# GpSimd's fills and weight parts held back until VectorE has routed or rounded, and the first steps of the recurrent layer reordered

**Profiler page.** How to read it: one execution, slowest core, us unless ns; L and a number is a source line. 1 busy time by engine, 2 the same in 40 slices (tenths; PEclk the granted TensorE clock), 3 DMA queues, 4 the chain that set the end, 5 groups by cost and what they waited for, 6 DMA issues and landing times.

```text
span 817.4 us, 13128 instructions
## 1 busy us (share of the span) xinstructions
PE 687.7 (84%) x4898; PEld 441.8 (54%) x4898; DVE 515.8 (63%) x1252; ACT 455.2 (56%) x633; POOL 236.1 (29%) x389
## 2 busy tenths in 40 slices
PE   4798575599998999997887866829899999969898
PEld 4674353488683444443566634516344444459886
DVE  5585758855366867773576556694686768463661
ACT  3586637366423888885124465531288988844430
POOL 6106213233411111012540342234010233175910
PEclk9857678599996999998899685969699999989999
DMA  9920002200004000000020000000310011023201
GB/s 227 371 75 2 1 1 64 55 1 2 0 1 133 1 2 2 2 2 2 0 92 1 1 1 1 0 0 1 132 49 2 2 46 47 2 70 97 104 1 52
DMA packets 19463, 33.62 MB, mean 41 GB/s; under 512 B 3152, under 2 KB 12904, under 8 KB 19144
## 3 DMA queue, kind: packets, MB, share of 16 engines
q1 hardware_dynamic: 19400, 32.78, 12.7%
HBM read 31.73 MB, written 1.05 MB: 40 GB/s over the span
## 4 chain that ended last, share of the span: by engine, by line
PE 71%; DVE 14%; ACT 7%; POOL 5%; issue 3%; DVEq 0%; POOLq 0%; ACTq 0%
PE ps L897 7%; PE ps L945 7%; PE ps L913 7%; PE ps L807 5%; PE ps L1073 5%; PE ps L887 4%; PE ps L925 4%; PE ps L757 4%; PE ps L1099 3%; PE ps L849 3%; PE ps L1017 3%; PE ps L740 2%; PE ps L624 1%; PE ps L597 1%; POOL p L2129 1%
## 5 line engine op out<-in xcount | busy, mean ns | idle before, releaser
L1902 DVE CUSTOM_DVE_ANT_0 junk<-ps,mask_q 128x512 bf16<-128x512 f32 x256 | 166.6, 688 | 60.6 <-PE ps L897 59.9
L1431 ACT ACTIVATE px<-ps 128x1024 f32<-128x1024 f32 x128 | 130.6, 1021 | 22.0 <-PE ps L925 16.4
L897 PE MATMUL ps<-kx,qt 50*128 50x512 f32 x256 | 103.0, 483 | 5.6 <-DVE qst L1902 4.1
L925 PE MATMUL ps<-qm,kx 50*128 50x512 f32 x256 | 95.4, 469 | 0.4 <-ACT ps L1147 0.4
L945 PE MATMUL ps<-px,vx 128*32 128x256 f32 x1024 | 79.1, 384 | 1.2 <-ACT px L1431 1.2
L897 PEld LDWEIGHTS ps<-kx,qt 50*128 50x128 f32 x256 | 44.3, 194 | 51.1 <-DVE qst L1902 24.3
L2227 POOL CAST mh<-qst 128x8 fp32r<-128x8 f32 x32 | 7.2, 224 | 205.3 <-DVE qst L1902 205.3
L913 PE MATMUL ps<-mask,ident 128*32 128x512 bf16 x768 | 61.2, 396 | 1.7 <-ACT px L1431 1.7
L2285 POOL TENSOR_TENSOR wlo<-wraw,whi 128x448 fp32r<-128x448 f32 (+2 forms) x52 | 55.9, 1114 | 19.2 <-ACT whi L1147 19.2
L512 PE MATMUL ps<-identr,xn 128*128 128x128 f32 x128 | 28.7, 376 | 38.0 <-DVE xn L1547 37.3
L1073 PE MATMUL ps<-whi,xqT 128*128 128x448 f32 x128 | 48.2, 376 | 6.0 <-DVE inter L2045 5.5
(11 more groups left out here) (307 smaller groups left out, 1548.8 us busy)
## 6 DMA issues: line engine op xcount, KB each, us to landing
wraw<-in_wg SPq DMA_DIRECT2D x4, 896.0 KB, 4.9
wraw<-in_wu SPq DMA_DIRECT2D x4, 896.0 KB, 6.3
mw<-in_mw SPq DMA_DIRECT2D x2, 1552.0 KB, 6.4
wraw<-in_wd SPq DMA_DIRECT2D x4, 768.0 KB, 4.5
gq<-in_gq SPq DMA_DIRECT2D x4, 688.0 KB, 15.2
uq<-in_uq SPq DMA_DIRECT2D x4, 688.0 KB, 18.4
dq<-in_dq SPq DMA_DIRECT2D x3, 768.0 KB, 21.8
mst<-in_maskT SPq DMA_DIRECT2D x4, 512.0 KB, 10.8
```

Of the source, the lines that this page charges most:

```text
L897: pe.matmul(ps[:, 4 + h, :], v("qt%d" % (u % 2))[rows(h), p * S + qt * P:p * S + (qt + 1) * P], kx[rows(h), gp, b * S2:(b + 1) * S2], star ...
L925: return pe.matmul(ps[:, 2 * (j % 2) + h, :], kx[rows(h), gp, c:c + P], v("qm%d" % (u % 2))[rows(h), :], start=False, stop=True, skip_grou ...
L1431: act.activation(v("px%d" % (j % 4))[:, :, :], ps[:, bank:bank + 2, :], ACT.Exp)\
L1902: dve.tensor_tensor_reduce(v("junk")[:, h, :], ps[:, 4 + h, :], v("mask_q")[:, qt, :], 1.0, -3.0e38, ALU.add, ALU.max, qst[:, b * QT + qt, ...
```

**Starting point.**

| what | value |
| --- | --- |
| time, median of 3 runs (lowest, highest) | 821.49 us (817.11, 824.53) |
| the profiled execution, its span | 819.14 us, 817.4 us |
| TensorE matmul busy | 687.7 us, 84% |
| VectorE busy | 515.8 us, 63% |
| ScalarE busy | 455.2 us, 56% |
| GpSimd busy | 236.1 us, 29% |
| chain that ended last | PE 71%, DVE 14%, ACT 7%, POOL 5%, issue 3% |

**Computes.**

```python
def rat_read(res, W, gamma, beta, num_outputs):       # start of the recurrent layer
    x = res.reshape(b, l, H, C)
    y = jnp.einsum('blhc,hoc->bloh', x, W)
    yn = (y - y.mean(-1)) * rsqrt(y.var(-1) + EPS)
    return (yn * gamma + beta).reshape(b, l, num_outputs * H)
...
def rat_write(res, y, wod_w, wab_w, wab_b, du_w, du_b):
    o_d = y @ wod_w.T
    delta = softplus(o_d[..., H:] @ du_w.T + du_b)    # low rank: 8 columns
...
def mixture(x):                                       # 8 experts, the best 2
    probs = softmax(x @ W_router.T)
    topk_p, topk_i = jax.lax.top_k(probs, 2)
    w = jnp.sum(one_hot(topk_i) * (topk_p / topk_p.sum())[..., None], axis=1)
    return x @ W_base.T + b_base + einsum('ter,eor,te->to', h, lora_B, w) * SCALING
...
def _L3_ffn_ref(hidden_states, w_gate, w_up, w_down):
    xq = fake_quant(hidden_states)
    inter = silu(xq @ w_gate.T) * (xq @ w_up.T)       # 1792 columns
    return fake_quant(inter) @ w_down.T               # round(x / scale), clipped, per token
```

**Change tried.** Four things are done. In the first layer norm VectorE takes all four statistics, GpSimd makes one root for all four tiles, and then the four tiles are normalised; one fill (`vs0`) goes from GpSimd to VectorE. In the recurrent layer's start the low-rank products and their copies come ahead of the first transposed reads, and the context's transposes behind them. In the mixture the fills for the second recurrent layer wait for the routed product (`hw_ok`). In the last layer the fourth quarter of item 10's low part, and so all later parts, wait for the first rounded tile (`iq_ok`).

```diff
 # TensorE, rat_attention
+                delta_weights(k)
                 turn_read(k, 0, 3, 0)
+                pe.wait_ge(*wmc_ok(k, 1))
+                if k == 0:
+                    context_turned()
+                projected(0)
                 if k == 0:
                     pe.wait_ge(*ctxT_ok(0, 1))
-                delta_weights(k)
-                projected(0)
-                pe.wait_ge(*wmc_ok(k, 1))
                 turn_read(k, 0, 3, 1)
...
 # TensorE, rat
                 rat_read(k, 0, 3)
-                if k == 0:
-                    context_turned()
                 rat_attention(k)
...
 # ScalarE, rat_read
                     ins.then_inc(rope_ok.sem, 1)
+                delta_weights(k)
+                read_turned(k, 0, 3, 0)
+                if k == 0:
                     act.wait_ge(*ctxt_ok(0, 1))
                     act_copy(v("ctxT")[:, :, :], ps[:, 6:6 + B, :]).then_inc(ctxT_ok.sem, 1)
-                read_turned(k, 0, 3, 0)
-                delta_weights(k)
                 read_turned(k, 0, 3, 1)
...
 # VectorE, norm
+                if n == 0:
+                    for t in range(NT):
+                        ins = dve.bn_stats(stats[:, t, :], x[:, t, :])
+                    step(ins)
+                    for t in range(NT):
+                        dve.bn_aggr(mv[:, t, :], stats[:, t, :]).then_inc(mv_ok.sem, 1)
+                    between()
+                    for t in range(NT):
+                        normalised(t)
+                    return
...
-                    if t == 1 and between:
-                        between()
...
 # VectorE, ahead of the first layer
-            ins.then_inc(id3_ok.sem, 1)
+            dve.memset(v("vs0")[:, :, :, :], 0.0).then_inc(id3_ok.sem, 1)
...
 # GpSimd, norm
+                if n == 0:
+                    pool.wait_ge(*mv_ok(n, NT))
+                    inverse_root(0, NT).then_inc(rstd_ok.sem, NT)
+                    return
...
 # GpSimd, rat_pads and rat
                 if k:
                     pool.wait_ge(*x_ok(2, 1))
+                    pool.wait_ge(*hw_ok(0, 1))
                     pool.memset(qks[:, :, :, :, :], 0.0)
-                step(pool.memset(vs_[:, :, :, :], 0.0))
+                    step(pool.memset(vs_[:, :, :, :], 0.0))
...
-                    pool.memset(v("qks0")[:, :, :, :, :], 0.0)
+                    step(pool.memset(v("qks0")[:, :, :, :, :], 0.0))
...
 # GpSimd, feed3
                 for i in range(2, len(ITEMS)):
+                    if i == 2 * NB3 + 2:
+                        rest(i, 0, 3)
+                        pool.wait_ge(*iq_ok(0, 1))
+                        rest(i, 3, 4)
+                        continue
                     rest(i, 0, 4)
```

**Effect.** Faster: a run takes 1.5% less time than it did.

The changed kernel takes 807.92 us (median of 4 runs, 805.33 to 809.29), the kernel before 820.85 us (4 runs, 817.11 to 824.53): ratio 0.9852, 95% interval [0.9813, 0.9891], or 12.9 us less. The forecast was 812.8 us in a range of 807 to 818.5.

What follows compares the result with a forecast made beforehand. The prediction took TensorE's waits for short serial VectorE steps as the limit, on nearly all serial time. Gains of 2.4 + 3.5 + 1.4 + 1.6 = 8.9 us led to 812.8 us, range 807 to 818.5.

Steps and rivals of the forecast that it cites:

- The routing is held by a fill, and undoing that is worth TensorE's idle 2.4 us: Second recurrent layer's lead-in: a 128x4 routing operation took 3.15 us until GpSimd's second fill ended; fix worth about 2.4 us.
- The fills end just ahead of the first root they could delay: After the routing: the moved fills, 3.5 and 1.8 us, start about 400.6 and end near 406.3, before that root.
- The rounding is worth the 3.0 us wait and 0.5 us of clock: Last layer, first 128x1792 scaling beside GpSimd's weight parts: fix gives TensorE's 3.0 us wait, perhaps 0.5 of slower clock.
- the delayed parts would meet the next tile at no cost: Last layer: the next tile's scaling meets the five delayed parts, but TensorE has other work, so nothing more is charged.
- The four statistics in a row bring the reads 1.4 us forward: Start: with one root, fourth normalised tile comes at roughly 12.8 us instead of 14.14; reads begin perhaps 1.4 us sooner.
- The low-rank products are worth 0.8 us at the start: Start: taking these products, 2.4 us on TensorE, out of the path ahead of the first projection adds 0.8 us.
- And about as much in the second recurrent layer: Second recurrent layer: taking the low-rank products out of the path gains about the same 0.8 us again.
- The strongest way to the other side: the collisions only move, and the kernel takes 823 us: Tile 1's scaling blocked 4.5 us, roots delayed by fills, first normalised tile 1.7 us later: 823 us; slower given 0.04.

**Why the prediction was right in its direction and range, and too small in its size.**

The main cause of the outcome is that TensorE no longer waits for three short pieces of serial work: the routing in the mixture, where GpSimd's fills held up one 128x4 step of VectorE; the rounding of the first hidden tile in the last layer, where GpSimd's weight parts held up the 128x1792 scaling; and, at the start, the low-rank products and the late normalised tiles ahead of the first projection. In the mixture and the last layer TensorE, no longer idle there, also kept its clock. In the two traces the three stages are worth 4.2, 4.5 and 4.1 us of a span that is 13.8 us shorter.

The traces of the other kernels bear this out stage by stage. The mixture's stage, from the first step of the routing to the next layer, took 18.2 us in all four kernels whose step was not held and 22.5 to 22.9 us in three whose step was held for 3.15 to 3.70 us; in a further one with the fills beside the routing the hold lasted only 1.36 us and the stage 19.3. The last layer's stage took 11.3 us in all three kernels whose parts wait, 15.9 in the four without that wait, and 14.6 in one without it whose TensorE was kept busy. The start, up to the operand of the second half's projection, took 26.2 us in the three kernels with the whole reordering and 30.2 to 31.6 in the four without any of it. The times alone are weaker: by the medians the changed kernel takes 3.0 us more when its fills no longer wait for the routed product, 2.6 us more when its weight parts no longer wait for the first rounded tile, and 4.1 us more without the reordering (9.7 of the 12.9 us), but the interval of each of these kernels overlaps that of the changed one.

- *The routing is held by a fill, and undoing that is worth TensorE's idle 2.4 us.* The mechanism is right and was shown by itself: with only the form of the 128x4 step changed, from TENSOR_SCALAR to SCALAR_TENSOR_TENSOR, and the fills left beside it, the step fell from 3.15 to 0.16 us and the kernel from 821.3 to 816.0 us. The size was too small: the idle time came back (2.6 us of lead), and the expert products behind it fell from 3.14 to 1.97 us, in all 4.2 us of lead by the next layer. The Trainium skill, in "SBUF — State Buffer", section "SBUF: two separate sides", calls the port pair that VectorE and GpSimd share "an exclusive lock, not a bandwidth split", taken by VectorE's operations in a two-port mode, and by those with two operands in this memory only against a GpSimd operation that reads it. By that rule a fill leaves the second form free, and holds the first if it runs in such a mode, which no run here shows by itself; the trace agrees with both, 3.15 us beside the fill against 0.16.
- *The fills end just ahead of the first root they could delay.* This did not hold: TensorE's faster products brought the first statistic sooner, and the root came about 1 us late. VectorE then waited for TensorE's next product anyway, so no later lead was lost by it.
- *The rounding is worth the 3.0 us wait and 0.5 us of clock.* Wait right, clock term mis-sized: the 14 transposes fell from 3.08 to 1.70 us, so the term is 1.4, and the stage 4.5 us. That the delayed parts would meet the next tile at no cost held: TensorE shows no wait there, and the next scaling took 1.15 us.
- *The four statistics in a row bring the reads 1.4 us forward.* Slightly too small: the second statistics begin 2.0 us earlier, and the projection's operand 1.8. (In two executions of the old start this operand differed by 0.4 us.)
- *The low-rank products are worth 0.8 us at the start.* Right for the wait: the projection's lead grows from 1.8 to 2.6 us, and with these products moved alone it began 0.8 us earlier than in an execution of the old order whose operand came at the same time. Missing was that the projection itself, at a granted clock of 0.84 in place of 0.50, took 2.35 us and not 3.78.
- *And about as much in the second recurrent layer.* This step failed: the wait of 0.8 us went, but no time was gained. There the projection did start 0.9 us further ahead, but its first half then took 3.75 us where it had taken 3.56, and the products behind it 1.04 us where they had taken 0.61; the lead was 9.4 us going in and 9.2 us in that layer's attention.
- *The strongest way to the other side: the collisions only move, and the kernel takes 823 us.* It was ruled out. Some did move: the first normalised tile came 1.3 us later (10.75 us against 9.45), the first root after the routing about 1 us late, and the second rounding step of the next tile took 1.79 us against 1.09. TensorE's transposes of the first tile began 0.2 us later, and it had no wait for the other two.

So the sum of 8.9 us (taken from 821.49 it gives 812.6, not the 812.8 that was forecast) had the waits nearly right and one kind of term almost wholly missing: what the granted clock gives, 1.4 us at the projection, 1.2 us at the expert products and 1.4 us at the transposes, of which the sum held 0.5. The measured 807.92 us lies only 0.9 us inside the range, and the 0.8 us that the second recurrent layer did not give offsets part of what was missing: that the time fell within the range is partly luck. That it is the clock, and not an earlier operand, was shown for the last two with the collisions left in: when added products kept TensorE busy through its two idle times, the expert products took 1.97 us and the transposes 1.75 us though VectorE was held as before. That kernel as a whole was no faster (822.39 us, 0.998 to 1.0052 of the kernel before): the added products overran the first idle time and gained nothing there, the second place gained 1.2 us, and the profiled execution lost 4.1 us in between, with the attention at half the clock. For the projection it was not tried by itself, but its time follows the granted clock: 3.78 us at 0.50, 2.94 at 0.66 with the low-rank products moved alone, 2.35 at 0.84. In the Trainium skill, "TensorE: Matmul & The Clock Gate", section "What's actually happening", it reads "the default state is throttled, and activity releases the throttle". The trace agrees at these places: 1.00 ahead of idle times of 2.43 and 3.03 us, 0.64 and 0.54 behind them, and 1.00 throughout where the idle time is gone. The length of an idle time alone does not tell, though: at the start of the changed kernel the clock fell behind one of 0.40 us, and in the routing of the kernel with the low-rank products moved alone it stayed at 1.00 behind one of 0.87.

What stays open: why the clock rises earlier at the start of the changed kernel, and why the wait that went in the second recurrent layer gave no time. The extra 1.0 us of lead that appears between the first recurrent layer's reads and the routing, where nothing was edited, can be chance: among the four kernels with the old start that stretch differs by 1.7 us. The low-rank products moved alone gave 4.3 us by the medians (0.9935 to 0.9981); the trace of that kernel is 2.4 us shorter, of which 1.4 came at the start and 0.5 in the second recurrent layer; the shorter hold in the routing gave 3.2, which owes nothing to the edit, and 2.4 were lost again where nothing was edited.

**What to carry to other kernels.**

When a short serial step makes TensorE wait, price the wait and then the work right behind it at the other clock level: here waits of 2.4 and 3.0 us cost another 1.2 and 1.4 us. A tiny VectorE operation that lasts until a GpSimd operation ends is the sign of a collision. Here it was removed in two ways: by moving GpSimd's fills behind the step, and, with a smaller edit, by writing the step in a form that was not held (0.16 us beside the same fills). A difference of 3 us in a kernel whose runs spread over 7 us is better read from the length of the stage concerned than from the medians alone, and from several traces: the two late stages repeated to within 0.1 us wherever nothing was held, but the start of the same program differed by 1.4 us between two executions.

**What the runs showed of the hardware that was not expected.**

- A hold can last longer than one GpSimd instruction, and need not. With the fills put back beside the routing of the changed kernel, the 128x4 step began inside the first fill and ended with the second (391.62 for 3.70 us, while the fills ran from 390.03 to 395.29); in the kernel with only the low-rank products moved, the same step beside the same fills took 1.36 us and ended with the first (399.11, the fill at 399.08). With the weight parts put back beside the rounding the 128x1792 scaling took 5.65 us from 761.90, through a row of parts of 0.98 us each that ended at 766.60. The Trainium skill, in "SBUF — State Buffer", section "SBUF: two separate sides", speaks of a lock for the whole instruction. The trace agrees in the one case; in the others the measurements decide, and the step was held across several.
- Nor does VectorE always lose. In the changed kernel the next scaling ran in 1.15 us beside five weight parts, and it was the parts that stretched, to 6.61 us from about 4.9 (five at 0.98); the rounding step right behind it then took 1.79 us against 1.09, so both engines lost in turn. Nor is the name of the operation enough: in the kernel before, a TENSOR_SCALAR of 128x1 took 0.15 us beside the same parts that held the one of 128x1792 right behind it for 5.61 us. What decides which engine is held, and for how long, is not shown.
- TensorE can be busy and still be granted half the clock for long: 0.50 over 18 us of attention in which it was busy for 17.3 us, where an execution of the kernel before, with the same code there, had 0.83 to 1.00 and was 4.1 us faster from the mixture to the last layer.
